# The first attention of a transformer tower: unrolled, split from the projection's bank, with the maxima as one row and P times V two blocks at a time

## The edit

- The units are written out one after the other; loop and registers are gone.
- Splitting: before, ScalarE copied the projection to SBUF (TQ) with scale and bias, and VectorE made both parts from there in two passes of 1024 columns. Now ScalarE writes the high part straight from the PSUM bank, and VectorE the low part from the same bank, each in halves of 512 columns. The score scale moves into the exponential. The bank comes free when the low part is written.
- The maxima: before, VectorE split them into two BF16 columns of a zeroed 128 x 128 tile, which TensorE turned by the identity into rows 96 and 97. Now TensorE turns each fp32r column itself into row 0; the second operand's halves change places.
- P times V comes for two key blocks in a row in every second slot.
- The A tiles of the unit after next move from slots 0 and 1 to slots 3 and 4, M from slot 7 to slots 6 and 7, D from slot 1 to slot 2. The next unit's B tiles begin in slot 1 (before: slot 2).

```diff
+        def split_of(u):
+            if u == 1:
+                return [PA[:, (2 + i) * S:(3 + i) * S].bitcast(F32R) for i in range(2)]
+            return HH[:, :], LL[:, :]
...
-        BSLOT = [0, 0, 1, 2, 1, 2, 2, 0]
...
+        BSLOT = [0, 1, 1, 1, 1, 2, 2, 0]
...
+        def slot_tiles1(u, i):
+            t = [("C", u, i, 0), ("C", u, i, 1)]
+            if i in (3, 4) and u + 2 < UNITS:
+                t += [("A", u + 2, i - 3)]
+            if i in (6, 7) and u + 1 < UNITS:
+                t += [("M", u + 1, i - 6)]
+            if i == 2 and u > 0:
+                t += [("D", u - 1)]
             return t
...
+        order1 = [("A", u, x) for u in range(2) for x in range(2)] + [("M", 0, x) for x in range(2)] + \
+            [t for u in range(UNITS) for i in range(KB) for t in slot_tiles1(u, i)] + [("D", UNITS - 1)]
...
+            def move(u):
+                sp.wait_ge(ll_done, ll_number(u, 1))
+                mb, mc = moved_b[u % 2], moved_c[u % 2]
+                high, low = split_of(u)
+                for dst, src, sem_ in [(q_of(u)[0:D1], high[0:D1], mb), (q_of(u)[D1:P], high[0:D1], mb),
+                                       (k_of(u)[0:D1], high[D1:P], mb), (k_of(u)[D1:P], low[D1:P], mb),
+                                       (q2_of(u)[D1:P], low[0:D1], mc), (k2_of(u)[D1:P], high[D1:P], mc)]:
                     sp.dma_start(dst.bitcast(F32), src.bitcast(F32)).then_inc(sem_, 16)
...
+            for u in range(UNITS):
+                p, j = u // 4, u % 4
+                if j == 0 and p + 1 < PAIRS:
+                    sp.wait_ge(wl_done, p + 1)
+                    sp.dma_start(WRAW[:, :, :, :].rearrange("p a b c -> p (a b c)"), a["w1"][p + 1]).then_inc(raw1, 16)
+                    sp.dma_start(qkb[:, (p + 1) % 2, :], a["qkb"][p + 1]).then_inc(raw1, 16)
+                sp.wait_ge(rot_ready, tile1[("C", u, KB - 1, 1)] + 1)
+                if u + 2 < UNITS:
+                    move(u + 2)
+                if j == 0:
+                    load_v(1, p)
+                elif j == 2 and p + 1 < PAIRS:
+                    load_v(0, p + 1)
...
-            def t_half(k, hh, hcol, n):
-                take(n)
-                nc.scalar.activation(TQ[:, HALF * hh:HALF * hh + HALF], rotT[k % NROT], ACT.Identity,
-                                     scale=qks[:, 0:1], bias=qkbs[:, hcol:hcol + 1]).then_inc(rot_done, 1)
...
+            def high_half(u, x):
+                take(("A", u, x))
+                if u >= 2 and x == 0:
+                    act.wait_ge(moved_b[(u - 1) % 2], 64 * ((u - 1) // 2 + 1))
+                    act.wait_ge(moved_c[(u - 1) % 2], 32 * ((u - 1) // 2 + 1))
+                nc.scalar.activation(split_of(u)[0][:, HALF * x:HALF * x + HALF], bank1(("A", u, x)), ACT.Identity,
+                                     bias=bias_of(u)).then_inc(hh_done, 1)
...
+            def m_copy(u, x):
+                take(("M", u, x))
+                nc.scalar.activation(q2_of(u)[0:1, HALF * x:HALF * x + HALF], bank1(("M", u, x))[0:1, :], ACT.Copy)\
+                    .then_inc(rot_done, 1)
...
-            def parts(u, n):
-                dve.wait_ge(rot_done, n + 1)
-                nc.vector.tensor_copy(HH[:, :], TQ[:, :]).then_inc(hh_done, 1)
-                dve.wait_ge(hh_done, u + 1)
-                nc.vector.tensor_tensor(LL[:, :], TQ[:, :], HH[:, :].bitcast(F32), ALU.subtract).then_inc(ll_done, 1)
...
+            def low_half(u, x):
+                dve.wait_ge(hh_done, ll_number(u, x))
+                cols = slice(HALF * x, HALF * x + HALF)
+                high, low = split_of(u)
+                nc.vector.scalar_tensor_tensor(out=low[:, cols], in0=bank1(("A", u, x)), scalar=bias_of(u),
+                                               in1=high[:, cols].bitcast(F32), op0=ALU.add, op1=ALU.subtract)\
+                    .then_inc(ll_done, 1)
...
-            def split_max(k, u, n):
-                dve.wait_ge(rowmax, n)
-                nc.vector.tensor_copy(MZ[:, k % 2, :, MROW], MC[:, k % 2, :]).then_inc(mz_hi, 1)
-                dve.wait_ge(mz_hi, u + 1)
-                nc.vector.tensor_tensor(MZ[:, k % 2, :, MROW + 1], MC[:, k % 2, :], MZ[:, k % 2, :, MROW], ALU.subtract)\
-                    .then_inc(mz_ready, 1)
...
+                for i in range(KB):
+                    for k in range(BSLOT[i]):
+                        if u + 1 < UNITS:
+                            row_max(u + 1, nb)
+                        nb += 1
+                    if i in (3, 4) and u + 2 < UNITS:
+                        low_half(u + 2, i - 3)
+                    if u > 0:
+                        if i in (3, 4, 5):
+                            recip(u - 1, i - 3)
+                        elif i == 7:
+                            recip(u - 1, 3)
+                            for lo in range(2):
+                                output(u - 1, lo)
+                    if u % 4 == 1 and i == 6 and u // 4 + 1 < PAIRS:
+                        split_w(u // 4 + 1)
...
+            def m_tile(u, x):
+                pe.wait_ge(rowmax, KB * u + 4 * x + 4)
                 for i in range(4):
-                    mm = pe.matmul(rotT[k % NROT][:, P * i:P * i + P], MZ[:, j % 2, 4 * hh + i, :], identB[:, :],
-                                   start=True, stop=True)
...
+            def b_tile(u, i):
+                if i == 0:
+                    pe.wait_ge(moved_b[u % 2], 64 * (u // 2 + 1))
+                if u > 0 or i >= 2:
+                    pe.wait_ge(rowmax, KB * u + i - 1)
...
+            def c_tile(u, i, x):
+                if i == 0:
+                    if x == 0:
+                        pe.wait_ge(moved_c[u % 2], 32 * (u // 2 + 1))
+                    pe.wait_ge(rot_done, act_freed1[tile1[("M", u, x)]])
+                at, cols = slice(P * i, P * i + P), slice(HALF * x, HALF * x + HALF)
+                pe.matmul(bank1(("C", u, i, x)), k_of(u)[:, at], q_of(u)[:, cols], start=True, stop=False)
+                pe.matmul(bank1(("C", u, i, x)), k2_of(u)[:, at], q2_of(u)[:, cols], start=False, stop=True)\
...
+            for u in range(UNITS):
+                nb = 0
+                for i in range(KB):
+                    for k in range(BSLOT[i]):
+                        if u + 1 < UNITS:
+                            b_tile(u + 1, nb)
+                        nb += 1
+                    for x in range(2):
+                        free(("C", u, i, x))
+                        c_tile(u, i, x)
+                    later = slot_tiles1(u, i)[2:]
+                    for kind, *of in later:
+                        if kind != "D":
+                            free((kind, *of))
+                            (a_tile if kind == "A" else m_tile)(*of)
+                    if i % 2 == 0:
+                        for k in (i - 2, i - 1):
+                            if i > 0:
+                                pv(u, k)
+                            elif u > 0:
+                                pv(u - 1, KB + k)
+                    for kind, *of in later:
+                        if kind == "D":
+                            free((kind, *of))
+                            den(*of)
+            for k in (2, 1):
+                pv(UNITS - 1, KB - k)
...
```

More of the change, by code:

```diff
@@ L19 @@
 F32R = mybir.dt.float32r
-BF16 = mybir.dt.bfloat16
 I32 = mybir.dt.int32
@@ L39 @@
 MROW = 96
-KC = MROW + 2
 CONV_ROWS = 99
@@ L82, in tower @@
         WP2 = sb("WP2", [MROW, B, 2, C])
-        MZ = sb("MZ", [P, 2, KB, P], BF16)
-        MC = sb("MC", [P, 2, KB])
+        MC = sb("MC", [P, 2, KB], F32R)
         DEN = sb("DEN", [P, HALF])
@@ L280, in wait_normed @@
                 eng.wait_ge(norm_act, 2 * (len(done) - of_token))
-        BSLOT = [0, 0, 1, 2, 1, 2, 2, 0]
[L289 to L305, removed]
-            return t
@@ L308, in key_of @@
[L308 to L326, removed]
+        BSLOT = [0, 1, 1, 1, 1, 2, 2, 0]
+        UNITS = 2 * H
+        def slot_tiles1(u, i):
[6 more added lines that the diff above has]
+                t += [("D", u - 1)]
+            return t
@@ new lines, in tower, with bank1, ll_number @@
+        order1 = [("A", u, x) for u in range(2) for x in range(2)] + [("M", 0, x) for x in range(2)] + \
+            [t for u in range(UNITS) for i in range(KB) for t in slot_tiles1(u, i)] + [("D", UNITS - 1)]
+        tile1 = {t: n for n, t in enumerate(order1)}
+        act_freed1 = [sum(t[0] != "A" for t in order1[:n + 1]) for n in range(len(order1))]
+        R1, E1 = len(order1), act_freed1[-1]
+        def bank1(t):
+            return rotT[tile1[t] % NROT]
+        def ll_number(u, x):
+            return 2 * u + x + 1
@@ L349, in tower @@
         tile2 = {t: n for n, t in enumerate(order2)}
-        act_freed = [R1 + sum(t[0] != "A" for t in order2[:n + 1]) for n in range(len(order2))]
+        act_freed = [E1 + sum(t[0] != "A" for t in order2[:n + 1]) for n in range(len(order2))]
         def a_number(q, m):
@@ L399, in _ @@
             sp.wait_ge(v_ready, 2 * TB)
-            move(1, 2)
```

(244 more changed lines are left out.)

128 lines of the change are left out of this document (13 added, 115 removed).

## The computation

```python
qkv = einsum('bnd,od->bno', x, qkv_w) + qkv_b          # x: (2, 1024, 192)
q, k, v = (heads(t) for t in split(qkv, 3, axis=-1))    # 12 heads of 64
scores = einsum('bhnd,bhmd->bhnm', q, k) / sqrt(64.)
attn = softmax(scores, axis=-1)
out = einsum('bhnm,bhmd->bhnd', attn, v)                # then out @ proj_w + proj_b
```

## Where the time went without the edit

| what | value |
|---|---|
| time, median of 3 runs | 1439.37 us (1436.96 to 1440.01) |
| the profiled execution: own time / span | 1440.32 us / 1438.5 us |
| TensorE, matmul busy | 1196.2 us, 83% of the span |
| VectorE busy | 915.8 us, 64% |
| ScalarE busy | 671.1 us, 47% |
| GpSimd busy | 504.6 us, 35% |
| chain that ended last, by engine | PE 60%, DVE 22%, issue 9%, ACT 3%, DMA 3% |

### Its profile

The page is one execution under the profiler, slowest core; times in us unless marked ns, Lnnn a source line. Parts: engine busy times, 40 slices in busy tenths (PEclk is TensorE's granted clock), DMA queues, the critical chain, the costliest instruction groups (busy, mean ns, idle before and its releaser), DMA issues.

```text
span 1438.5 us, 16650 instructions
## 1 busy us (share of the span) xinstructions
PE 1196.2 (83%) x5532; PEld 666.8 (46%) x5532; DVE 915.8 (64%) x1096; ACT 671.1 (47%) x1215; POOL 504.6 (35%) x270
## 2 busy tenths in 40 slices
PE   2648898898989889989999867888888889657899
PEld 1645444444444444444444754333333333116788
DVE  5545778877777878777875747677777777116100
ACT  2423444444435444434444352666777667422333
POOL 2124656647655756655667060000000000001500
PEclk8688999999989999999999966999999999557899
DMA  3243422332224213312330000000000000110000
GB/s 111 69 126 91 99 63 52 77 75 61 58 48 105 58 44 83 85 44 58 71 77 0 1 17 0 1 8 5 4 5 5 5 6 10 62 48 3 20 12 14
DMA packets 33979, 64.15 MB, mean 45 GB/s; under 512 B 5290, under 2 KB 20093, under 8 KB 33693
## 3 DMA queue, kind: packets, MB, share of 16 engines
q1 hardware_dynamic: 21376, 57.08, 15.7%
q10 hardware_dynamic: 12544, 6.29, 1.5%
HBM read 16.03 MB, written 9.58 MB: 18 GB/s over the span
## 4 chain that ended last, share of the span: by engine, by line
PE 60%; DVE 22%; issue 9%; ACT 3%; DMA 3%; SPq 1%; DVEq 0%; POOL 0%; ACTq 0%; POOLq 0%
PE PS L1412 9%; PE PS L1264 8%; PE PS L1223 6%; PE PS L1378 5%; DVE MC L949 5%; PE PS L1208 5%; PE PS L1421 4%; PE PS L1528 4%; PE PS L1306 4%; DVE MZ L955 4%; PE PS L1307 4%; DVE LL L1071 3%; PE PS L1493 2%; PE PS L1351 2%; DVE QK L1061 2%
## 5 line engine op out<-in xcount | busy, mean ns | idle before, releaser
L552 POOL TENSOR_TENSOR PA<-PA 128x1024 f32<-128x1024 f32 x144 | 362.3, 2516 | 91.6 <-ACT PA L708 87.0
L708 ACT ACTIVATE PA<-PS 128x512 f32<-128x512 f32 x384 | 208.8, 594 | 289.3 <-PE PS L1307 285.9
L1071 DVE TENSOR_REDUCE LL<-PS 128x1 fp32r<-128x1024 f32 x192 | 231.6, 1222 | 98.0 <-PE PS L1404 98.0
L949 DVE TENSOR_REDUCE MC<-PS 128x1 f32<-128x1024 f32 x192 | 226.3, 1217 | 99.3 <-PE PS L1223 98.9
L763 ACT ACTIVATE PA<-PS 128x512 f32<-128x512 f32 x384 | 202.4, 600 | 89.6 <-PE PS L1412 89.0
L1264 PE MATMUL PS<-PA,V 128*64 128x512 f32 x768 | 212.8, 634 | 0.0
L1412 PE MATMUL PS<-QK 64*128 64x512 f32 x384 | 156.2, 490 | 44.5 <-DVE QK L1061 41.5
L1306 PE MATMUL PS<-QK 128*128 128x512 f32 x384 | 159.5, 415 | 2.1 <-ACT QK L681 2.1
L1404 PE MATMUL PS<-QK 64*128 64x512 f32 x384 | 154.9, 479 | 6.4 <-DVE LL L1071 5.9
L1223 PE MATMUL PS<-QK 128*128 128x512 f32 x380 | 123.4, 436 | 41.8 <-DVE MC L949 41.8
L1307 PE MATMUL PS<-QK 98*128 98x512 f32 x384 | 156.7, 408 | 0.0
(11 more groups left out here) (173 smaller groups left out, 1581.3 us busy)
## 6 DMA issues: line engine op xcount, KB each, us to landing
QK<-HH SPq DMA_DIRECT2D x96, 256.0 KB, 4.8
QK<-LL SPq DMA_DIRECT2D x48, 256.0 KB, 4.6
VD<-BIG ACTq DMA_DIRECT2D x16, 384.0 KB, 3.0
V<-VD SPq DMA_DIRECT2D x12, 512.0 KB, 4.9
OD<-BIG SPq DMA_DIRECT2D x48, 34.0 KB
WRAW<-in_w SPq DMA_DIRECT2D x6, 256.0 KB, 3.8
out<-HT SPq DMA_DIRECT2D x16, 96.0 KB, 1.6
WP<-in_wp SPq DMA_DIRECT2D x1, 1152.0 KB, 7.3
```

The costliest lines, as they stand in the source:

```text
L552: nc.gpsimd.tensor_tensor(psum_of(j), prob(i), psum_of(j), ALU.add).then_inc(psum_step, 1)
L708: nc.scalar.activation(prob(i)[:, HALF * x:HALF * x + HALF], rotT[k % NROT], ACT.Exp)\
L949: nc.vector.tensor_reduce(MC[:, k % 2, i:i + 1], scoreB[i % 2], AX.XY, ALU.max, negate=True)\
L1071: nc.vector.tensor_reduce(MZ2[:, i, at:at + 1], scoreB[head], AX.XY, ALU.max, negate=True).then_inc(rowmax, 1)
```

## Expected

TensorE, in program order, was taken to set the first attention's 28.2 us unit. Terms -3.3 + 3.2 - 0.2 = -0.3 us per unit, -7 us in 24, plus about -5 us in the prologue, gave 1427 us, range 1395 to 1453.

## Measured

The kernel became slower: 1465.57 us median (1452.32 to 1478.75, 4 runs) against 1438.16 us before.

What follows compares the result with a forecast made beforehand.

Steps and rivals of the forecast that it cites:

- the wait for the copies: First attention, first score block of each unit: TensorE waits for copied queries and keys, +2.7 us per unit.
- the lower clock of TensorE behind that wait: First attention: lower granted clock behind each TensorE stop, named only in the slower case, no term in the sum.
- the strongest way to the other side: First attention: copies, projection's bank and score blocks hold TensorE 4.7 us per unit, lower clock; 29 us, 1453 us; slower 0.31.
- The gains: First attention: shorter TensorE waits and less switching, together -3.3 us per unit.
- the wait on a row maximum: First attention, before a score block: TensorE's 1.79 us wait goes, as VectorE no longer splits a unit from SBUF.
- the BF16 cast of the maxima: First attention, VectorE: the 2.33 us cast goes; its wait on TensorE was put at 0.5 us per unit.
- the weight split: First attention: now a slot earlier than its use, it should save another 0.5 us per unit.
- pairs: First attention: P times V in pairs should save 0.5 us of switching per unit, an estimate.
- The maxima's copy: First attention, before the first score block: TensorE waits half a us for this copy, +0.5 us per unit.
- What VectorE's shorter queue gives back elsewhere: First attention: the shorter VectorE queue saves time at other places, -0.2 us per unit.
- The start: Prologue: loses two exposed splits and one cast, about -5 us.

## Review

### Why the prediction was wrong

The forecast was 1427 us, 11 us faster than before; measured were 1465.6 us, 27 us slower. The main cause is one wait: TensorE, which works in program order, stops at the first score block of each unit until the DMA copies of that unit's queries and keys have landed, 83.7 us in all in the profile after and none before. With the score blocks begun two slots later, and nothing else edited, the kernel took 1359.7 us; with a third buffer, so that the copies start earlier and the blocks stay, it took 1360.0 us.

Two steps of the forecast failed. The wait for the copies was put at 2.7 us a unit and measured 3.6, and the lower clock of TensorE behind that wait was put at nothing in the sum. The sum came to -0.3 us a unit; measured were +1.8 (28.0 to 29.8 us).

- **The place of the cost was right, its size was not.** The forecast had the copies start at the end of the last transposed score tile, TensorE arrive at the block 3.9 us later, the fourth copy land after 6.6, and so a wait of 2.7 us a unit. Arrival was right (in one unit the tile ended at 473.02 and TensorE was free at 476.84 us, 3.8 us later). The landing was not: the fourth copy was issued after 1.8 us, where 2.2 were assumed, but took 4.9 to 6.9 us, 5.6 in the mean of the 22 units, in place of the 4.4 that one median row gave. That row was a median over copies at all places in a burst, while the block waits for the last of four in a row. Eight of the 22 took 6.4 to 6.9 us and make up nearly half of the 1.2 us above the row. The wait was 3.6 us a unit (83.7 over 23).
- **The clock was left out of the sum.** It stood only in the strongest way to the other side, there as 29 us a unit and 1453 us. The runs show it: after stops of 3.1 us (before 269.38 us) and 4.5 us (before 481.30 us) products followed at 0.43 us for some 3 us, with a granted clock of 0.50 between 271.0 and 273.8 us; after a stop of 1.95 us, in the kernel with the blocks one slot later, they kept 0.23. In the 5 us from the start of the block the granted clock was 0.50 to 0.68 in 17 of the 22 units that wait for a copy from LL, and 1.00 in the other five. Over the units the granted clock was 0.97 before, 0.95 after, and 1.00 in both kernels without the wait. From the kernel after to the one with the third buffer a unit fell from 29.8 to 25.0 us, by 4.8: the copy wait is 3.5 of it, and 1.3 is TensorE's busy time for the same number of products (583.2 against 552.4 us). The kernel before lost time to the clock too, so the change added less than this: by estimate from the granted clocks (1 - 0.95) x 684 against (1 - 0.97) x 644 us, 34 against 19, or 0.65 us a unit. The Trainium skill, "TensorE: Matmul & The Clock Gate", section "HAM oscillation — how this bites in real kernels", tells of a kernel in which a wait for a DMA in every tile makes TensorE start the next tile at the lower clock each time. The trace here agrees for 17 of 22 units, and in many of them the first products of the block still ran at full pace.
- **The gains were nearly right.** The forecast took off 3.3 us a unit: 1.8 for the wait on a row maximum behind the split into high and low part, 0.5 for the BF16 cast of the maxima, 0.5 for the weight split, 0.5 for pairs. The first three were waits of TensorE, 67.1 us before, 2.8 us a unit over 24 units, and the new ones that stand for them (9.1 on maxima, 4.6 on the projection's bank) 0.6, so these three gave 2.2 us and not 2.8. P times V for one key block took 1.01 us in the chain when it stood alone, and 1.87 for two blocks in a row, so four pairs give 0.6 us.
- **The small terms.** The maxima's copy was put at 0.5 us a unit and cost 0.3 (6.9 over 23). What VectorE's shorter queue gives back elsewhere was put at -0.2; no such gain is seen. The start was put at -5 us; the first unit's additions begin 5.5 us sooner.
- **The strongest way to the other side** was the right mechanism: copies, bank and score blocks hold TensorE for 4.7 us a unit, with a lower clock behind each stop. It was given a chance of 0.31. The waits measured come to 4.5 us (copies 3.6, maxima 0.4, their copy 0.3, bank 0.2). But its price does not follow from its own terms: 28.2 - 3.3 - 0.2 + 4.7 is 29.4 us a unit and, with the shorter start, about 1463 us, not 29 and 1453. So the edge of the range was set some 10 us too low.

Put together, the 2.1 us a unit between forecast and measurement are 0.9 of copy wait, some 0.65 of clock (the estimate above) and 0.6 of new short waits; the other terms nearly cancel. The same by the waits: the profile lists 106 us of waits of TensorE in the stage after against 70 us before, 36 us more, where the stage grew by 41 (643.8 to 684.7 us between the first and the last unit). TensorE's busy time there grew by 4 us, although the pairs should have saved 24 x 0.6 = 14 us; the 15 us of lower clock are what took them back, by that estimate. Without the copy wait the change is worth 80 us (1360.0 with the third buffer against 1440.1 before).

### What to carry to other kernels

When tiles are moved within a pipeline, list for each transfer what used to lie between its start and its use. Here the two projection tiles and a denominator stood between the start and the use, which came 9.6 us after the tile, and nobody waited; moving them away and the use one slot nearer left 3.8 us for copies that land 6.7 to 8.7 us after the first issue, and made this the longest wait of the stage. For such a transfer take the landing of the last of a burst, not the median of all. Price a stop of TensorE at more than its length where the profile shows products at half their pace behind it; the cheapest repair here was one line, a later use in the slot order.

### What the runs showed of the hardware

- Four copies of 256 KB from some partitions to others, issued one after the other within 1.8 us, landed 6.7 to 8.7 us after the first issue (1.8 us until the fourth was issued, 4.9 to 6.9 us from there). Holding back the two copies behind them shortened the wait by 0.6 us a unit, not more than the scatter may explain. The Trainium skill, "DMA: Bandwidth & Descriptors", section "Rules for kernel authors", says that two transfers to disjoint halves of the partitions do not run beside each other, as both spread over the same 16 engines; the trace agrees as far as it goes, with the 16 engines 95% busy between 478 and 481 us, while the fourth copy was under way.
- The fourth copy took 4.9 to 5.1 us in 13 of 22 units, 5.7 in one and 6.4 to 6.9 in eight. In the unit at 474.86 us, a long one, loads of weights and biases were issued right behind the copies, but so they were behind those at 236.02 and 598.03 us, which took 5.0 us. One thing does go with the long ones: in each of the eight, a transfer on the instruction queue q8 (16 KB) lies between 1.9 us before and 4 us after the issue of the fourth copy, and in none of the other 14. The same holds in the kernel with the blocks one slot later (the four that took 6.5 us or more) and in the one with two copies held back (the five that took 5.3 us or more). Between 260 and 740 us there were 13 such transfers after and 4 before, so the written-out code may have a part in the wait. No run took them away, so this is not shown.
- With two copies held back, the engines were 92 to 99% busy between 403 and 407 us, then 5% until the block at 408.04 us: the block began about 1 us after the last data had moved.
- The cast of 8 maxima per partition took 2.33 us in the kernel before, and in the kernel after, where it is gone, the weight cast of 128x512 took its place as the slow one: 2.12 us where it took 0.41 before.

```profile
L900 DVE CAST WH<-WRAW 128x512 fp32r<-128x512 f32 x4 | 8.5, 2123 | 0.0
```

  In both places additions of GpSimd, of 2.4 us each, run beside. After the change, for one, a weight cast began at 290.29 us and took 2.12 us, to 292.41, and an addition ran from 289.76 for 2.37 us, to 292.13. The Trainium skill, "SBUF — State Buffer", section "Who interferes with whom", says that a VectorE copy or cast in its two-port mode and a GpSimd operation exclude each other for the whole instruction, the later one waiting; the times agree with a cast that waits out an addition, but no run here took the additions away, so this is not shown.
- The time of the kernel after scattered by 26 us over four runs, that of before by 16 us over seven, and those of the two kernels without the wait by 13 to 15 us.
